# Expert rows transposed and split two units ahead, with a third buffer, in a state-space and mixture-of-experts kernel

## The edit

A third buffer is added for the rounded rows, for their rests and for the weighed rows; the three lie where the shared expert's weights lie, which are no longer read by then. The rows of unit k+2, in place of those of k+1, are transposed, copied and split in unit k. In the first two units this is done at the unit's end, from unit 2 on at its start; so between the gate and up products of unit 1 and those of unit 2 stand the transposes of unit 3 and then those of unit 4. The gathers keep two buffers and go out one unit earlier in the same way. TensorE's loop has a body of six units, run seven times, in place of two units, run 22 times. The waits before a third buffer is written again refer to one unit further back.

```diff
+        thirds = ExitStack()
+        third_hi = thirds.enter_context(nc.sbuf_tensor("third_hi", [P, H], F32R))
+        third_lo = thirds.enter_context(nc.sbuf_tensor("third_lo", [P, H], F32R))
+        third_y = thirds.enter_context(nc.sbuf_tensor("third_y", [P, H], F32))
+        thirds.close()
         ws_gu = sb("ws_gu", [P, KH, 4 * I])
...
+        x_hi = [e_xT_hi[:, 0, :], e_xT_hi[:, 1, :], third_hi[:]]
+        x_lo = [e_xT_lo[:, 0, :], e_xT_lo[:, 1, :], third_lo[:]]
+        y_row = [e_y[:, 0, :], e_y[:, 1, :], third_y[:]]
...
-            def step(k, par, loads):
+            def step(k, j, loads):
...
-                if not static or k < UNITS - 1:
-                    x_turn(k + 1, 1 - par, loads)
-                up(k, par, 0, *now)
+                if not static or 1 < k < UNITS - 2:
+                    x_turn(k + 2, j % 2, loads)
+                up(k, j % 3, 0, *now)
                 if not static or k > 1:
                     down(k - 2, *before)
                 if not static or k:
                     h_turn(k - 1)
-                up(k, par, 1, *now)
-
-            step(0, 0, 16)
+                up(k, j % 3, 1, *now)
+                if static and k < 2:
+                    x_turn(k + 2, j % 2, loads)
+
+            x_turn(1, 1, 16)
+            step(0, 0, 32)
             step(1, 1, 32)
             pe.wait_ge(down_added, 1 + NT + 2)
-            with pe.Fori(1, UNITS // 2) as r:
-                for half in range(2):
-                    step(r * 2 + half, half, (r + half) * 16 + 16)
-            step(UNITS - 1, 0, 0)
+            with pe.Fori(0, (UNITS - 5) // 6) as r:
+                for j in range(2, 8):
+                    step(r * 6 + j, j, r * 48 + ((j + 2) // 2 + 1) * 16)
+            for k in range(UNITS - 3, UNITS):
+                step(k, k, ((k + 2) // 2 + 1) * 16)
...
-                if k > 1:
-                    act.wait_ge(eu_ready, 1 + k - 1)
+                if k > 2:
+                    act.wait_ge(eu_ready, 1 + k - 2)
                 f(e_xT[:], TX[:], ACT.Copy)
-                f(e_xT_hi[:, par, :], TX[:], ACT.Copy).then_inc(exT_copied, 1)
+                f(x_hi[k % 3], TX[:], ACT.Copy).then_inc(exT_copied, 1)
...
-                if k > 1:
-                    act.wait_ge(scattered, (k - 1) * 16)
-                f(e_y[:, par, :], YO[:], ACT.Identity, scale=t_w[:, k:k + 1], bias=zero[:]).then_inc(ey_taken, 1)
+                if k > 2:
+                    act.wait_ge(scattered, (k - 2) * 16)
+                f(y_row[k % 3], YO[:], ACT.Identity, scale=t_w[:, k:k + 1], bias=zero[:]).then_inc(ey_taken, 1)
...
+            split_rows(1)
+            gather(3)
             for k in range(UNITS):
-                if k < UNITS - 1:
-                    split_rows(k + 1)
-                if k + 3 < UNITS:
-                    gather(k + 3)
+                if 1 < k < UNITS - 2:
+                    split_rows(k + 2)
+                if 1 < k < UNITS - 4:
+                    gather(k + 4)
                 if k:
                     split_hidden(k - 1)
                 hidden_of(k)
+                if k < 2:
+                    split_rows(k + 2)
+                    gather(k + 4)
```

More of the change, by code:

```diff
@@ L838, in in_parts, with up @@
                 return mm(dst, a_lo, w_hi, start=False, stop=final)
-            def up(k, par, half, e, ring):
+            def up(k, slot_, half, e, ring):
                 if half == 0:
@@ L848, in up @@
                     w = [a[:, bass.ds(ring, 1), t, half * I:(half + 1) * I].rearrange("p a n -> p (a n)") for a in (e_gu_hi, e_gu_lo)]
-                    rows = [a[:, par, t * P:(t + 1) * P] for a in (e_xT_hi, e_xT_lo)]
+                    rows = [a[slot_][:, t * P:(t + 1) * P] for a in (x_hi, x_lo)]
                     last = in_parts(dst[:, 0:I], rows, w, t == 0, t == KH - 1)
@@ L1198, in weigh @@
                 act.wait_ge(ey_ready, 1 + k + 1)
-                if k > 1:
-                    act.wait_ge(scattered, (k - 1) * 16)
-                f(e_y[:, par, :], YO[:], ACT.Identity, scale=t_w[:, k:k + 1], bias=zero[:]).then_inc(ey_taken, 1)
+                if k > 2:
+                    act.wait_ge(scattered, (k - 2) * 16)
+                f(y_row[k % 3], YO[:], ACT.Identity, scale=t_w[:, k:k + 1], bias=zero[:]).then_inc(ey_taken, 1)
             def step(k, par):
-                if k < UNITS - 1:
-                    x_copy(k + 1, 1 - par)
+                if 1 < k < UNITS - 2:
+                    x_copy(k + 2, par)
                 gate_of(k)
@@ L1217, in _ @@
             x_copy(0, 0)
+            x_copy(1, 1)
             for k in range(UNITS):
@@ L1338, in split_rows @@
             def split_rows(k):
-                par = k % 2
                 pool.wait_ge(exT_copied, k + 1)
-                g.tensor_tensor(e_xT_lo[:, par, :], e_xT[:], e_xT_hi[:, par, :].bitcast(F32), ALU.subtract).then_inc(xT_split, 1)
+                g.tensor_tensor(x_lo[k % 3], e_xT[:], x_hi[k % 3].bitcast(F32), ALU.subtract).then_inc(xT_split, 1)
             def hidden_of(k):
@@ L1357, in scatter @@
                 pool.wait_ge(ey_taken, 1 + k + 1)
-                pool.indirect_dma_start(out, bass.IndirectOffsetOnAxis(ap=t_tok[:, k:k + 1], axis=0), e_y[:, k % 2, :], None,
+                pool.indirect_dma_start(out, bass.IndirectOffsetOnAxis(ap=t_tok[:, k:k + 1], axis=0), y_row[k % 3], None,
                                         compute_op=ALU.add).then_inc(scattered, 16)
```

## What the kernel has to compute

```python
combine = jnp.sum(jax.nn.one_hot(topk_idx, E, dtype=x.dtype) * topk_w[..., None], axis=1)
gu = jnp.einsum('th,ehj->etj', x, w_gate_up)        # H = 512, 2 * I = 704
h = _swiglu(gu, I)
y = jnp.einsum('eti,eih,te->th', h, w_down, combine)
gu_s = x @ shared_gate_up
y = y + _swiglu(gu_s, SI) @ shared_down
```

## Baseline

| | |
|---|---|
| median of 3 executions | 1011.99 us (1010.04 to 1012.99) |
| profiled execution, its own time | 1009.75 us |
| span of the profile | 1007.7 us |
| TensorE matmuls (PE) busy | 884.3 us, 88% |
| VectorE (DVE) busy | 820.5 us, 81% |
| GpSimd (POOL) busy | 744.8 us, 74% |
| ScalarE (ACT) busy | 530.8 us, 53% |
| chain that ended last | PE 55%, DVE 16%, issue 14%, POOL 8%, DMA 4% |

### Profiler output for the unedited kernel

The page is one execution under the profiler, slowest core; times in us unless marked ns, Lnnn a source line. Parts: engine busy times, 40 slices in busy tenths (PEclk is TensorE's granted clock), DMA queues, the critical chain, the costliest instruction groups (busy, mean ns, idle before and its releaser), DMA issues.

```text
span 1007.7 us, 16774 instructions
## 1 busy us (share of the span) xinstructions
PE 884.3 (88%) x4352; PEld 649.7 (64%) x4353; DVE 820.5 (81%) x1348; ACT 530.8 (53%) x1001; POOL 744.8 (74%) x465
## 2 busy tenths in 40 slices
PE   6778556679999899998999999989999999988993
PEld 2323244556666566665666665669999999977992
DVE  5788899999999899989999646678989989898000
ACT  2777834446666566665766332235555554543541
POOL 1536699898999799998997201148888888876873
PEclk9787765599999999999999999999999999999998
DMA  6467832372226622382220420157777787774333
GB/s 201 164 253 294 327 120 95 120 298 92 85 84 240 231 71 83 110 332 97 83 84 32 150 72 21 37 185 207 180 183 220 193 219 196 194 207 93 73 63 42
DMA packets 70499, 151.94 MB, mean 151 GB/s; under 512 B 7841, under 2 KB 25121, under 8 KB 64818
## 3 DMA queue, kind: packets, MB, share of 16 engines
q1 hardware_dynamic: 59922, 126.78, 36.6%
q0 software_dynamic: 10528, 24.65, 12.4%
HBM read 112.61 MB, written 38.80 MB: 150 GB/s over the span
## 4 chain that ended last, share of the span: by engine, by line
PE 55%; DVE 16%; issue 14%; POOL 8%; DMA 4%; ACT 1%; DVEq 1%; SPq 0%; POOLq 0%; ACTq 0%
PE bank L719 9%; PE bank L836 8%; PE bank L838 8%; PE bank L837 8%; PE bank L738 6%; DVE bank L1474 5%; POOL dbu L1280 4%; PE bank L656 4%; DVE gs L1488 4%; PE bank L585 3%; DMA m_u<-u_scratch 2%; PE bank L825 2%; POOL g_p L1296 1%; PE bank L857 1%; PE bank L618 1%
## 5 line engine op out<-in xcount | busy, mean ns | idle before, releaser
L1280 POOL TENSOR_TENSOR dbu<-bcs,m_w 128x2048 f32<-128x2048 f32 x64 | 296.6, 4636 | 19.5 <-DMA u_scratch<-p_u 8.5
L1009 ACT ACTIVATE bank<-m_dt,c_a 128x512 f32<-128x512 f32 x256 | 171.9, 686 | 168.8 <-DVE gs L1488 168.5
L1474 DVE TENSOR_TENSOR_SCAN bank<-bank,dbu 128x512 f32<-128x512 f32 x192 | 229.8, 1215 | 11.8 <-issue 7.6
L719 PE MATMUL bank<-ws_gu,f_xnT 128*128 128x352 f32 x576 | 187.5, 464 | 1.9 <-ACT f_hT L1031 1.6
L656 PE MATMUL bank<-ident,gs 128*128 128x128 f32 x768 | 134.3, 308 | 52.0 <-DVE gs L1488 44.2
L656 PEld LDWEIGHTS bank<-ident,gs 128*128 128x128 f32 x768 | 98.3, 156 | 106.4 <-DVE gs L1488 84.9
L836 PE MATMUL bank<-e_gu_hi,e_xT_hi 128*128 x376 | 129.3, 344 | 6.5 <-DVEq L1655 5.5
L719 PEld LDWEIGHTS bank<-ws_gu,f_xnT 128*128 128x128 f32 x576 | 103.5, 191 | 46.7 <-issue 1.9
L1488 DVE TENSOR_TENSOR gs<-bank,bcs 128x512 f32<-128x512 f32 x192 | 127.0, 668 | 0.0
L838 PE MATMUL bank<-e_gu_hi,e_xT_lo 128*128 x376 | 121.3, 323 | 0.0
L837 PE MATMUL bank<-e_gu_lo,e_xT_hi 128*128 x376 | 121.2, 322 | 0.0
(11 more groups left out here) (183 smaller groups left out, 1682.1 us busy)
## 6 DMA issues: line engine op xcount, KB each, us to landing
bcs<-bc_scratch SPq DMA_DIRECT2D x32, 1024.0 KB, 9.1
e_gu<-in_wgu SPq DMA_DIRECT2D x30, 704.0 KB, 6.3
e_dn<-in_wdn SPq DMA_DIRECT2D x16, 512.0 KB, 4.2
p_x<-in_x SPq DMA_DIRECT2D x4, 1024.0 KB, 6.8
u_scratch<-p_u SPq DMA_DIRECT2D x4, 1024.0 KB, 4.3
silu_z_scratch<-p_sz SPq DMA_DIRECT2D x4, 1024.0 KB, 6.0
dt_scratch<-p_dt SPq DMA_DIRECT2D x4, 1024.0 KB, 4.5
m_dt<-dt_scratch SPq DMA_DIRECT2D x16, 256.0 KB, 3.5
```

What stands on the lines that cost most here:

```text
L719: last = mm(dst[:, 0:I], lhs[t], ws_gu[:, t, off:off + I], start=t == 0, stop=t == KH - 1)
L1009: f(HS[k % RING_H][:], m_dt[:, q % 2, :], ACT.Exp, scale=c_a[:, q, n:n + 1]).then_inc(exp_done, 1)
L1280: g.tensor_tensor(part_, Bs[:, gr * GRP:(gr + 1) * GRP, :], w, ALU.mult).then_inc(dbu_ready, 1)
L1474: v.tensor_tensor_scan(to, h, dbu[:, n, :], 0.0, ALU.mult, ALU.add).then_inc(scan_done, 1)
```

## Timing with the edit

Run time stayed within half a per cent, up by 0.37%.

| | before | changed |
|---|---|---|
| median, 19 executions each | 1012.0 us (1009.02 to 1015.64) | 1015.79 us (1011.36 to 1019.4) |
| ratio to before | | 1.0037, 95% interval 1.0025 to 1.0049 |
| profiled execution, own time | 1009.75 us | 1019.15 us |
| span of the profile | 1007.7 us | 1017.2 us |

The changed kernel is slower by 3.8 us. The two profiled executions differ by more, since that of before is a quick one and that of after is nearly the slowest of its 19. So the traces are compared from one unit to the next, not end to end.

A forecast was written before the change was run, and what follows sets the result against it. The prediction took TensorE to bound the experts' stage, busy for all of 40 us in mid-stage. A gain of 0 plus a new wait made 0 + 1.8 = +1.8 us, so 1013.8 us, with a range of 1010.8 to 1016.2 us.

The forecast's parts named there:

- Two units ahead gains nothing: Experts' stage, mid-stage: rows already have 2.1 us of slack and TensorE waits for none, so the gain is about 0.
- A new wait between units 1 and 2, for the gather of unit 4: Between units 1 and 2: TensorE, done with unit 3's transposes, stands until unit 4's rows land, 1.7 us, at worst 3.8 us.
- The wait for the single PSUM bank: Between units 1 and 2: units 3 and 4 share one PSUM bank; unit 3's rounded copy ends at 676.40 us.
- Its size, 1.7 us: TensorE's stand from about 675.1 us until unit 4's rows land at 676.8 us, 3.7 us after 673.11 us.
- The sum: Whole kernel: gain of 0 plus the new wait, 0 + 1.8 = +1.8 us, giving 1013.8 us.
- within 0.3%: Whole kernel: the changed time stays within 0.3% of the time before; chance 0.73.
- slower by over 0.3%: Whole kernel: the change makes it slower by over 0.3%; chance 0.19, mainly from a costly fetch of the longer loop body.
- Nothing behind gives it back: Experts' stage after the new wait: bound by TensorE, so the time lost is not regained later.
- The longer loop body as the main part of the chance of a slower kernel: TensorE's loop: fetching a body three times as long may cost time; main part of the 0.19 for slower by over 0.3%.
- The strongest way to the other side, less waiting around the changes of expert: Around changes of expert: ready rows and the third buffer remove 3 us of idle time, giving 1009 us; no separate chance given.

## Looking back

### Why the change made the kernel slower, and where the prediction was right and wrong

The main cause is one stand of TensorE at the start of the experts' stage. To get from one unit ahead to two, the rows of units 3 and 4 are transposed directly one after the other, between units 1 and 2. The rows of unit 4 are still on their way then: in the trace of the changed kernel TensorE waited 3.15 us for their gather, after which it ran partly at 1.2 GHz (granted clock 0.65 from 680 to 684 us, 0.92 to 688 us) and lost another 1.40 us. The kernel before with nothing but the two waits put into it (for the bank and for that gather) took 1.0038 (1.0021 to 1.0055) of its time; the change as a whole took 1.0037 (1.0025 to 1.0049), 1015.79 us against 1012.0 us. With a third buffer for the gathered rows, which lets the gathers go out earlier, the changed kernel was at 1.0014 (1.0001 to 1.0027).

The traces show the same with less spread than the ratios. This table has the time from the transposes of hidden rows in unit 1 to those in unit 3 in each trace, how much longer it is than in the kernel before, and what is left of that without the 0.43 us of transposes that only changed their place:

| kernel | unit 1 to 3, us | longer by | left |
|---|---|---|---|
| before | 13.63 | | |
| changed | 18.62 | 4.99 | 4.56 |
| before, with both waits | 18.08 | 4.45 | 4.45 |
| before, with the wait for the bank alone | 15.25 | 1.62 | 1.62 |
| changed, transposes of unit 4 later in unit 2 | 18.08 | 4.45 | 4.02 |
| changed, with 20 matmuls in the wait | 17.11 | 3.48 | 3.05 |
| changed, with a third buffer for gathered rows | 15.33 | 1.70 | 1.27 |

Without a wait for a gather 1.3 to 1.6 us are left, which is the bank; with one, but with the clock kept up, 3.05 us; with both, 4.0 to 4.6 us.

*Two units ahead gains nothing: right.* The prediction said that the rows' rest was ready 2.1 us before it was read, that none of TensorE's waits was for rows, and that more lead was therefore worth 0. After unit 2 the changed kernel keeps the same distance to the one before: by the start of the transposes of hidden rows it is 8.38 us in unit 2 and 8.38 us in unit 33 of the two traces, not 0.1 us won in 31 units. In the kernel before TensorE was busy for 40 of 40 us in mid-stage.

*A new wait between units 1 and 2, for the gather of unit 4: right.* It is in the trace, at that place, with the DMA as what ended it. The wait for the single PSUM bank, which the prediction also named, is the first 1.12 us of it.

*Its size, 1.7 us: too small.* The prediction took 3.7 us for the gather, the median over nine gathers, and put the longest, 5.8 us (a wait of 3.8 us), only beside it. This gather was waited for until 5.1 us after its issue, which made 3.15 us of standing. (The 1.7 us are counted from 675.1 us, while unit 3's transposes end at 674.62 + 0.65 = 675.27 us, and the sum then has 1.8 us; neither slip matters beside the 3.15 us.) In the kernel before this gather had more than 8 us until its use (issued at 673.11 us, used at 681.40 us), so its landing time had not mattered. Why gathers take longer at one time than at another is not shown. The Trainium skill, in "DMA: Bandwidth & Descriptors", section on the anatomy of one DMA on the software path, fits such a transfer by 2.0 us plus its bytes over 436,000 per us; an estimate by that page for these 256 KB is 2.6 us, and the measurements (3.4 us at the least in the traces before and after, 5.1 us here) lie above it.

*What a stand costs beyond itself: missing.* The sum had only the wait in it. From the transposes of unit 4 to those of unit 5 the changed kernel took 8.14 us; with 20 matmuls in the wait whose result nothing reads, so that TensorE never stood there, it took 6.74 us, at a granted clock of 1.00. So 1.40 us are the clock. A stand of 1.56 us, for the PSUM bank alone, left the clock at 1.00 and the whole at 0.9996 (0.998 to 1.0012). The length of a stand alone does not decide it. At the end of the kernel TensorE stands for the hidden rows in every trace; before the change, after 2.80 us of it, the clock was 1.00 (993 to 997 us), in the changed kernel, after 2.71 us, it was 0.57 (1002 to 1006 us). A stand of 2.28 us for split weights left it at 1.00 in the kernel with the 20 matmuls (908 to 912 us) and at 0.57 in the one with both waits (909 to 913 us). The Trainium skill says in "TensorE: Matmul & The Clock Gate", section "What's actually happening", that TensorE's clock is let through at half rate after it has been idle and at full rate again after sustained work; the trace agrees here, with 0.65 from 680 to 684 us, around the end of the stand of 3.15 us, and 1.00 from 688 us on.

*The sum:* +1.8 us predicted, +3.8 us measured as medians, within the range given (1010.8 to 1016.2 us) and outside the likeliest case, "within 0.3%" at 0.73; it is the case "slower by over 0.3%", at 0.19. The loss is twice the forecast, and that the range held it is in part luck: its top allows for 4.2 us, little more than the longest wait (3.8 us), and nothing in it is for the clock. In the pair of traces the terms are 3.15 + 1.40 = 4.55 us; these are one execution each, and the medians need not show the same sum.

*Nothing behind gives it back: right for the mass of it.* In the stretch in which TensorE waits for the weights of experts (some 896 to 940 us of the changed kernel) the distance went from 8.38 to 9.27 us, and stood at 8.88 us at the last unit, 0.44 us of the fall being the one group of transposes fewer in unit 45. One stand of 3.11 us for split weights was in that stretch too, with the clock at 0.83 from 908 to 918 us. Over these units the kernel with both waits and the one with the wait for the bank won 0.22 and 0.45 us on the kernel before, and the one with the third gather buffer lost 0.24 us, so the 0.9 us are not traced to the change.

*The longer loop body as the main part of the chance of a slower kernel: wrong.* The loop of six units runs from unit 2 to unit 43, and the distance stays the same to 0.1 us from unit 2 to unit 33. The kernel became 0.37% slower by the wait and the clock instead. *The strongest way to the other side, less waiting around the changes of expert, did not come:* TensorE's waits for the split weights were 6.5 us in the trace of the changed kernel and 5.5 us in that of before, and between 4.5 and 7.3 us in the others.

What stays open: the changed kernel with the transposes of unit 4 put behind the down projection of unit 0, within unit 2, gave 1.0015 (0.9997 to 1.0033). Its wait moved to the gather of unit 5 (2.42 us, clock 0.81 and 0.76 behind it), and its trace lost 4.0 us at this place, more than the ratio shows. A small rest of 1.0014 remained with the third gather buffer; the wait for the bank (1.18 us of the 1.27 us left in its trace) fits it, but was not taken out to test it. The clock's 1.40 us stand on the traces of single executions: the interval of the kernel with the 20 matmuls, 1.0 to 1.0031, overlaps with that of the change.

### What to carry to other kernels

Before a stage is made to run further ahead, look whether its consumer ever waits for it; here it did not, and the whole effect of the change was the price of getting ahead. That price falls in the first units, where the steps of several units are squeezed into one place: lay every transfer's issue and landing beside its new time of use there, with the slowest landing of the trace and not the median. Where the engine that sets the time is TensorE, reckon for a new stand of 2 to 3 us also with slower matmuls behind it, by the rows at the lower clock: here they came behind some stands of that length and not behind others.

### What the runs showed of the hardware

- In the changed kernel, in the stretch of 4 us in which a stand of TensorE of 3.15 us ended, the granted clock was 0.65 (0.57 with one of 3.01 us in the kernel before with both waits); behind stands of 1.18 and 1.56 us in the experts' stage it was 1.00. The length alone did not decide it: 2.28 us were followed by 0.57 in one trace and by 1.00 in another, and two stands close together, of 1.33 and 1.0 to 1.2 us at the start of the stage (before 667 us), by 1.00 in the trace before and by 0.82 in one of the changed order. Matmuls of 128x352 at the lower clock took 0.49 us and not 0.32 us.
- 20 matmuls whose result nobody reads, in place of the stand, kept the clock at 1.00 and shortened the unit behind by 1.40 us.
- Gathers of 128 rows of 2 KB took from 3.3 to 6.7 us from issue to landing in the traces of this stage. Loads of the experts' weights run beside some of them; that these are the reason was not tested.
